# The second head's maximum takes its constant from PSUM, and one row-tile split of the next batch moves six slots

### What is the reference?

```python
h = jnp.maximum(_layernorm(x), 0.0)
qkv = (h @ w_qkv).reshape(b, n, 3, H, hd).transpose(2, 0, 3, 1, 4)
q, k, v = qkv[0], qkv[1], qkv[2]
attn = jnp.einsum('bhnd,bhmd->bhnm', q, k) * scale
attn = jnp.where(attn_mask[None, None] == 0, -jnp.inf, attn)
attn = jax.nn.softmax(attn, axis=-1)
o = jnp.einsum('bhnm,bhmd->bhnd', attn, v).transpose(0, 2, 1, 3).reshape(b, n, d)
o = o @ w_proj + b_proj
ln = (o - mu) * jax.lax.rsqrt(var + LN_EPS) * ln_gamma + ln_beta
return x + (o + ln)
```

### What does the change do?

Two things. The constant that VectorE adds to the second head's extreme is copied once to one column of `ps_t` that the transposes leave alone, and the addition reads it there instead of in SBUF; the addition also waits until ScalarE has copied the previous slot's transposes out of `ps_t`. And the first row tile of the next batch is split in slot 16 instead of slot 10.

```diff
-SPLIT_AT = {10: 0, 17: 1, 18: 2, 19: 3, 20: 4, 21: 5, 22: 6, 23: 7}
+SPLIT_AT = {16: 0, 17: 1, 18: 2, 19: 3, 20: 4, 21: 5, 22: 6, 23: 7}
...
+        log_scale_2 = ps_t[:, TILES - 1, 0:1]
...
+        scale_kept = sem("scale_kept")
...
             def grow_max(g):
 
                 dve.wait_ge(masked, 2 * g + 2)
-                nc.vector.tensor_tensor(grown_max[:, g % 2, 1:2], neg_max[:, 1:2], log_scale[:], ALU.add).then_inc(max_grown[1], 1)
+                since(dve, pt_high, g)
+                nc.vector.tensor_tensor(grown_max[:, g % 2, 1:2], log_scale_2, neg_max[:, 1:2],
+                                        ALU.add).then_inc(max_grown[1], 1)
...
             dve.wait_ge(consts_ready, 5)
+            nc.vector.tensor_copy(log_scale_2, log_scale[:]).then_inc(scale_kept, 1)
+            dve.wait_ge(scale_kept, 1)
             run(batch)
```

### What does the profiler show before the change?

How to read it: one execution, slowest core, us unless ns; L and a number is a source line. 1 busy time by engine, 2 the same in 40 slices (tenths; PEclk the granted TensorE clock), 3 DMA queues, 4 the chain that set the end, 5 groups by cost and what they waited for, 6 DMA issues and landing times.

```text
span 3398.8 us, 81180 instructions
## 1 busy us (share of the span) xinstructions
PE 3238.5 (95%) x29218; PEld 1969.9 (58%) x29218; DVE 2871.7 (84%) x5033; ACT 2774.9 (82%) x4486; POOL 2535.8 (75%) x2295
## 2 busy tenths in 40 slices
PE   5899999999999999999999999999999999999997
PEld 3565655656566565665656556565565655656554
DVE  6779889798888988889798888988889888897886
ACT  5787888888788887888878788887888878888774
POOL 6468778596786968768597785967869687685865
PEclk9999999999999999999999999999999999999998
DMA  5587777878777887787887778787787877888764
GB/s 180 115 154 163 146 147 165 151 161 155 158 153 148 165 157 158 148 150 163 157 165 146 147 158 151 160 156 155 153 150 163 156 160 146 152 158 158 164 122 102
DMA packets 1586813, 519.91 MB, mean 153 GB/s; under 512 B 1502064, under 2 KB 1534832, under 8 KB 1586416
## 3 DMA queue, kind: packets, MB, share of 16 engines
q1 hardware_dynamic: 1586416, 514.73, 76.4%
HBM read 109.84 MB, written 37.75 MB: 43 GB/s over the span
## 4 chain that ended last, share of the span: by engine, by line
PE 56%; issue 17%; DVE 15%; POOL 6%; ACT 3%; DMA 2%; SPq 1%; DVEq 0%; POOLq 0%; ACTq 0%
PE ps_f L490 20%; PE ps_s L444 17%; PE ps_o L472 12%; DVE ps_s L616 7%; PE ps_t L453 6%; DMA pt<-p_half 2%; POOL p_half L1005 2%; DVE grown_max L609 2%; DVE pt L603 1%; DVE neg_max L616 1%; ACT probs_even L882 1%; DVE o_st L659 1%; DVE norm_t L669 1%; POOL mask L1068 1%; ACT p_half L867 1%
## 5 line engine op out<-in xcount | busy, mean ns | idle before, releaser
L616 DVE CUSTOM_DVE_ANT_0 ps_s<-ps_s,mask,score_scale 128x1024 f32<-128x1024 f32 x1024 | 1279.1, 1291 | 217.5 <-PE ps_s L444 204.0
L1005 POOL TENSOR_TENSOR p_half<-probs_even,p_half 128x1280 f16<-128x1280 f32 x256 | 670.0, 2617 | 438.6 <-ACT p_half L867 436.8
L1005 POOL TENSOR_TENSOR p_half<-w_stage,p_half 128x1280 f16<-128x1280 f32 x256 | 671.6, 2624 | 329.5 <-ACT p_half L867 329.5
L472 PE MATMUL ps_o<-pt,v 128*64 128x256 f16 x12288 | 771.0, 275 | 30.9 <-DMA pt<-p_half 22.1
L472 PEld LDWEIGHTS ps_o<-pt,v 128*64 128x64 f16 x12288 | 634.2, 110 | 220.0 <-issue 196.6
L855 ACT ACTIVATE pt<-ps_t 128x768 f16<-128x768 f32 x512 | 414.5, 810 | 320.4 <-PE ps_t L453 320.1
L882 ACT ACTIVATE probs_even<-ps_s,grown_max 128x1024 f32<-128x1024 f32 x512 | 567.8, 1111 | 111.8 <-issue 88.2
L490 PE MATMUL ps_f<-ht,w_hi 128*128 128x512 f16 x2024 | 644.7, 380 | 0.2 <-DVE q_lo L645 0.2
L882 ACT ACTIVATE w_stage<-ps_s,grown_max 128x1024 f32<-128x1024 f32 x512 | 569.2, 1113 | 69.8 <-issue 47.1
L444 PE MATMUL ps_s<-k_hi,q_lo 64*128 64x512 f16 x2048 | 397.9, 384 | 95.2 <-ACT probs_even L882 65.8
L603 DVE TENSOR_TENSOR pt<-ps_t,pt 128x768 f16<-128x768 f32 x512 | 484.8, 947 | 0.5 <-ACT pt L855 0.5
(11 more groups left out here) (119 smaller groups left out, 5196.9 us busy)
## 6 DMA issues: line engine op xcount, KB each, us to landing
w_stage<-in_x SPq DMA_DIRECT2D x128, 256.0 KB, 3.1
inv_b<-inv_rows SPq DMA_DIRECT2D x512, 64.0 KB, 2.7
xt<-in_x SPq DMA_DIRECT2D x124, 256.0 KB, 3.0
out<-xt SPq DMA_DIRECT2D x120, 256.0 KB, 3.1
pt<-p_half SPq DMA_TRANSPOSE x512, 5.0
pt<-in_adj SPq DMA_DIRECT2D x2, 2048.0 KB, 18.0
inv_rows<-inv_turned SPq DMA_DIRECT2D x256, 16.0 KB
w_stage<-in_L_gnn_w_qkv SPq DMA_DIRECT2D x4, 768.0 KB, 8.1
```

Source lines behind the costliest of these rows:

```text
L472: last = nc.tensor.matmul(to[h * HD:(h + 1) * HD], v[:, w // 2, ve, t, col:col + HD], pt[:, c % 2, :, h * TILES + t, pe_, :], start=(t == ...
L616: nc.vector.tensor_tensor_reduce(ps_s[:, h, :], ps_s[:, h, :], mask[:, j, :], score_scale[:], HUGE, ALU.add, ALU.min, neg_max[:, h:h + 1]) ...
L1005: nc.gpsimd.tensor_tensor(p_half[:, g % 2, :, 1, :], blocks[g % 2][:, 0:TURNED, :], p_half[:, g % 2, :, 0, :], ALU.subtract).then_inc(p_sp ...
```

### How fast was the old version?

| | |
|---|---|
| time, median of 3 | 3396.6 us (3393.71 to 3397.86) |
| the profiled execution | 3400.91 us, span 3398.8 us, granted clock 0.993 |
| TensorE (PE) busy | 3238.5 us, 95% |
| VectorE (DVE) busy | 2871.7 us, 84% |
| ScalarE (ACT) busy | 2774.9 us, 82% |
| GpSimd (POOL) busy | 2535.8 us, 75% |

### What happened to the run time?

Run time went down by 2.4%.

The kernel after the change takes 3313.36 us (median of four, 3313.06 to 3314.86), against 3396.15 us for the kernel before, timed beside it: a ratio of 0.9758, with a 95% interval of 0.9741 to 0.9775. The profiled execution took 3313.06 us, with a span of 3310.9 us at the same granted clock as before (0.993).

What follows compares the result with a forecast made beforehand. TensorE was taken as busy 95% of the span, idle mostly through the loop over one score buffer. Taking 45 us off for the addition and counting 2 us for the split, it predicted 3350 us, 3318 to 3382.

Steps and rivals of the forecast that it cites:

- the long additions: VectorE's addition at L609, 159 to 2482 ns: read as waits for GpSimd, expected about 170 ns each with one operand in PSUM.
- 179 us off VectorE's time: L609's 266.4 us less 512 additions of 0.17 us; only part of this saving was said to be on the path.
- the addition's new wait: VectorE's wait before L609: claimed to cost nothing, since ScalarE copies those transposes before starting either exponential.
- how much of it lies on the path: TensorE's score matmuls wait 86.7 us for exponentials: half, 45 us, comes off; L609 holds about 68 us of the chain.
- the split's 2 us: Moving 0.61 us of ScalarE and 1.17 us of GpSimd to a lighter slot, fifteen times, counted as 2 us.
- The strongest way to the other side: Earlier exponentials meet the turning DMA and GpSimd's split; the moved tile adds 1.17 us fifteen times: about 3410 us; slower 0.04.

### Why was the prediction right in kind and too small in size?

**What made the kernel faster.** A slot is the work on 128 rows of queries for one pair of heads, 32 to a batch. In each, TensorE's next scores wait for the second exponential, which waits for VectorE's addition of one column to the second head's maximum; that is the loop meant below. The addition had both operands in SBUF. GpSimd held it up in 342 of 512 slots, in all but one of them until a GpSimd operation ended, by 184 us in all and up to 2.3 us at once. With one operand in PSUM it takes 157 to 160 ns in every slot. That alone brought the kernel from 3396 to 3323 us; moving the split of one row tile of the next batch into two f16 parts from slot 10 to slot 16 as well brought it to 3313 us. With everything else of the change kept and the constant back in SBUF, the stalls came back (median 340 ns, maximum 1895 ns) and the kernel took 3387 us. The cause is shown.

**What held up.** The prediction read the long additions as waits for GpSimd by an instruction with both operands in SBUF, as they were, and expected about 170 ns each and 179 us off VectorE's time. It was 157 ns and 266.4 - 80.6 = 186 us. That the addition's new wait, for ScalarE's copy of the previous transposes, would cost nothing held too: VectorE shows no idle time that ends with it.

**The step that failed: how much of it lies on the path.** The prediction took about half of the 86.7 us that TensorE's matmuls of the scores waited for exponentials, 45 us, "as the rest has other causes or gives way to TensorE's own queue". With the PSUM operand alone the gain was 73 us. Of that wait 28.5 us were left, so 58 us went; and the gain was larger than that fall. This term and the split's 2 us, which came out as 10 us, were both too small; with either of them as measured and the other as predicted the time would still have been in the range, at 3322 or 3342 us. Part of the difference lies in matmuls that count as busy: their busy time fell from 3238.5 to 3224.7 us by the whole change, at the same granted clock (0.993). A matmul's record is 0.38 us long while the next one starts 0.215 us behind it, so every stop also shows about 0.17 us of an unfinished matmul as busy time, and 114 stops fewer (125 to 11) are 19 us by this estimate, against the 14 us that the busy time fell. If that is so, the wait in the profile undercounts what a stop costs, and halving it undercounted again.

**A better way to the size was in the trace of before.** What counts is how the stalls are spread over slots. A slot in which nothing is held up takes 6.23 us. Sorted by how far the addition went over 159 ns (the 448 slots of batches 2 to 15, worked out from the trace; the 261 with less than 0.3 us are left out, as their length goes by other things):

| stall, us | slots | mean stall, us | slot, us | over 6.23 us |
|---|---|---|---|---|
| 0.3 to 0.6 | 74 | 0.50 | 6.32 | 0.09 |
| 0.6 to 0.8 | 27 | 0.71 | 6.49 | 0.26 |
| 0.8 to 1.2 | 70 | 0.92 | 6.69 | 0.46 |
| over 1.2 | 16 | 1.76 | 7.53 | 1.30 |

About 0.45 us of a stall is free in the mean, and the rest lengthens the slot. Slots times excess gives 7 + 7 + 32 + 21 = 67 us; with the PSUM operand alone these 14 batches were 66 us shorter in the trace. In all 512 slots the parts of the stalls beyond 0.45 us sum to 74 us, and the PSUM operand brought 73 us. The prediction had one such slot in hand (0.94 us of stall, 0.5 us of idle TensorE) and did not multiply it out. A fixed delay of 0.34 us put ahead of the addition in all 512 slots of the kernel after, 174 us in sum, cost only 22 us in its one execution, while uneven stalls of 184 us in sum cost 73 us. That those 22 us came through at all says that the slack is not there in every slot.

**The moved split: 2 us predicted, 10 us measured on top of the PSUM operand, 6 us by itself.** The prediction rightly saw GpSimd crowded in the slots that the split left, but took the relief as nearly free of effect. In the kernel before, slot 13 took 7.74 us in the mean, 1.5 us too long. The chain of waits of one batch, in the kernel before, shows it running through the split (`h_first`) to the long operation on the next half of the probabilities (`p_half`) and the DMA that turns it (start, duration; "issue" is time without a wait that the profile shows):

```profile
1571.99 2.62 POOL p_half L1005
1574.61 0.63 POOL ot_lo L993
1575.23 1.12 POOL h_first L999
1576.35 1.43 POOL xt L974
...
1581.76 2.59 POOL p_half L1005
1584.35 0.02 issue
1584.37 4.85 DMA pt<-p_half
1589.22 0.25 issue
1589.46 1.50 PE ps_o L472 x24
```

GpSimd works here with no gap over 0.15 us, so 1.12 us of split make the next half of the probabilities about as much late, and TensorE stood idle 1.48 us for it. Moving the split alone shortened slot 13 from 7.74 to 6.31 us, but saved only 6 us in all: GpSimd, now earlier, stretched the addition of slot 12 to 1.79 us instead of 0.90 us, and the slot from 6.51 to 7.39 us. With the addition out of GpSimd's reach the same move is worth 10 us. That is less than slot 13's 1.5 us fifteen times, since the PSUM operand alone had already brought slot 13 from 7.74 to 7.03 us. An expectation of 15 to 20 us, made before the runs from slot 13 alone, left out both.

**The strongest way to the other side did not come about.** By it TensorE would wait for the turning DMA instead of the exponentials. But its matmuls of the values wait 12.3 us for that DMA after the change, 22.1 us before. What stays open: with a further addition that stalls for 115 us in all, put behind what the second exponential waits for, the kernel took 3329 us, 15 us more. TensorE's waits for exponentials hardly changed (25.3 to 26.6 us); those for the DMA and for VectorE's subtraction grew by 10.6 and 5.1 us. How the stalls reach these was not taken apart.

### What carries over to other kernels?

A VectorE operation whose minimum is short and whose median and maximum are far above it, always in one shape, may be waiting for someone: compare its ends with those of GpSimd's operations, and if they agree and it reads two operands in SBUF, try one of them in a free column of PSUM. In this kernel what that saves was read slot by slot, as the part of each stall beyond the slack of the loop, and not as a share of the wait in sum; and moving GpSimd's work about is best judged after that, since it shifts which operation the stalled one meets, as with slot 12 here.

### What did the runs show of the hardware beyond what was expected?

Independent additions of one column on VectorE, 147 to 160 ns long each, start 67 ns apart, so five of them delay the one behind by 0.34 us and not by 0.75 us or more. An operand in PSUM costs such an addition nothing here: 157 ns, against 159 ns at best with both operands in SBUF. And a GpSimd operation does not always hold such an addition up: 43 additions with both operands in SBUF took 159 to 161 ns wholly inside a GpSimd power of one column of about 0.55 us.
